# Attention stages of a two-layer transformer block: PSUM banks by the batch's parity, items moved at the seams of a step, diagonal masks

### What does this kernel compute?

```
x = x + tanh(g_xattn[0]) * xattn0(layernorm(x), ctx, ctx)      # stage A
x = x + tanh(g_ffn[0])   * bitlinear_ffn(layernorm(x))         # stage B
x = x + tanh(g_xattn[1]) * xattn1(layernorm(x), ctx)           # stage C
x = x + tanh(g_ffn[1])   * block(layernorm(x))                 # stages D and E
```

### What was edited?

Three edits, all in the attention stages.

1. **Banks** (A, C and D): the bank of slot u of a batch with parity n is (u + n) % 3, and the wait of slots 0 to 2 is worked out from the last slot of the other parity in the same bank. With n = 1 slots 0, 1, 2 wait for slots 13, 14, 15 of the batch before, with n = 0 for slots 14, 15, 13.
2. **Items**: in C, PR- goes ahead of x7 on PE, and ahead of s14 on DVE. In D, T1- goes ahead of x3 on PE and ahead of NM0 on DVE; p0 goes behind x3, p5 behind x5, p1 behind x6 and p2 behind x7 on PE, and ACT follows. The order of the items among themselves on PE, without the blocks, is the same as before in both stages, so each keeps its work bank.
3. **Masks** (D): the mask matmul covers only the 2 x 128 columns of the tile on the diagonal, in every slot. The columns beside the diagonal are first written by the products.

```
-    "C": "x0 p0 NM1- x1 ... x5 OT- x6 v0 NM0 x7 PR- T0",
+    "C": "x0 p0 NM1- x1 ... x5 OT- x6 v0 NM0 PR- x7 T0",
-    "C": "s0 s1 ... s12 s13 s14 s15 NM1 PR- T0",
+    "C": "s0 s1 ... s12 s13 PR- s14 s15 NM1 T0",
-MHA_PE = "x0 NM1- T0- x1 v1- x2 p3 x3 T1- p0 x4 p4 p5 x5 OT- p1 x6 NM0 p2 x7 v0 PR-"
+MHA_PE = "x0 NM1- T0- x1 v1- x2 p3 T1- x3 p0 x4 p4 x5 p5 OT- x6 p1 NM0 x7 p2 v0 PR-"
-MHA_ACT = "... p0 t8 t9 p4 p5 t10 t11 OT- p1 t12 t13 NM0 p2 t14 t15 v0"
+MHA_ACT = "... p0 t8 t9 p4 t10 t11 p5 OT- t12 t13 p1 NM0 t14 t15 p2 v0"
-MHA_DVE = "... R1 s6 s7 NM0 s8 s9 T1- N s10 s11 PX- s12 s13 s14 s15 NM1 PR-"
+MHA_DVE = "... R1 s6 s7 T1- NM0 s8 s9 N s10 s11 PX- s12 s13 s14 s15 NM1 PR-"
...
+            def bank(n, u):
+                return (u + n) % 3
+
+            def before(n, u):
+                if u > 2:
+                    return u - 2
+                return max(p for p in range(16) if bank(1 - n, p) == bank(n, u)) - 15
...
-                    done = 16 * b + (u - 2 if u > 2 else (0, -2, -1)[u])
+                    done = 16 * b + before(n, u)
...
-                    mm(out, self.IDB[:], MASKQ[:, t, None, 0:keys].broadcast_to((P, 2, keys)), start=True, stop=False, skip_group_check=True)
+                    mm(out[:, :, keys - P:keys], self.IDB[:], MASKQ[:, None].broadcast_to((P, 2, P)), start=True, stop=False, skip_group_check=True)
...
-                    mm(out, self.IDB[:], MASKK[:, None, 0:S - first].broadcast_to((P, 2, S - first)), start=True, stop=False, skip_group_check=True)
+                    mm(out[:, :, 0:P], self.IDB[:], MASKK[:, None].broadcast_to((P, 2, P)), start=True, stop=False, skip_group_check=True)
```

More of the change, by code:

```diff
@@ L36 @@
     "A": "x0 NM1- v1- x1 p0 T1- x2 p1 x3 OT- x4 p2 x5 NM0 v0 x6 PR- x7 T0",
-    "C": "x0 p0 NM1- x1 p1 x2 p2 x3 v1- x4 p4 T1- p3 x5 p5 OT- x6 v0 NM0 x7 PR- T0",
+    "C": "x0 p0 NM1- x1 p1 x2 p2 x3 v1- x4 p4 T1- p3 x5 p5 OT- x6 v0 NM0 PR- x7 T0",
 }
@@ L44 @@
     "A": "s0 s1 s2 s3 s4 s5 T1- s6 s7 NM0 s8 s9 N p2 s10 s11 s12 s13 PR- s14 s15 NM1 T0",
-    "C": "s0 s1 s2 s3 s4 s5 p2 s6 s7 NM0 s8 s9 T1- s10 s11 p5 N s12 s13 s14 s15 NM1 PR- T0",
+    "C": "s0 s1 s2 s3 s4 s5 p2 s6 s7 NM0 s8 s9 T1- s10 s11 p5 N s12 s13 PR- s14 s15 NM1 T0",
 }
-MHA_PE = "x0 NM1- T0- x1 v1- x2 p3 x3 T1- p0 x4 p4 p5 x5 OT- p1 x6 NM0 p2 x7 v0 PR-"
-MHA_ACT = "t0 t1 NM1- t2 t3 v1- R t4 t5 p3 t6 t7 p0 t8 t9 p4 p5 t10 t11 OT- p1 t12 t13 NM0 p2 t14 t15 v0"
-MHA_DVE = "s0 s1 R0 s2 s3 T0- s4 s5 R1 s6 s7 NM0 s8 s9 T1- N s10 s11 PX- s12 s13 s14 s15 NM1 PR-"
+MHA_PE = "x0 NM1- T0- x1 v1- x2 p3 T1- x3 p0 x4 p4 x5 p5 OT- x6 p1 NM0 x7 p2 v0 PR-"
+MHA_ACT = "t0 t1 NM1- t2 t3 v1- R t4 t5 p3 t6 t7 p0 t8 t9 p4 t10 t11 p5 OT- t12 t13 p1 NM0 t14 t15 p2 v0"
+MHA_DVE = "s0 s1 R0 s2 s3 T0- s4 s5 R1 s6 s7 T1- NM0 s8 s9 N s10 s11 PX- s12 s13 s14 s15 NM1 PR-"
 class Kernel:
@@ L520, in exps @@
                         filled(act, s, "v1-")
-                    s_.activation(EX[:, t], st_bank[t % 3], ACT.Exp).then_inc(exp_done, 1)
+                    s_.activation(EX[:, t], st_bank[bank(n, t)], ACT.Exp).then_inc(exp_done, 1)
                 def raw_half(s, x):
@@ L790, in scores @@
                     for k, (x, y) in enumerate(PARTS):
-                        i = mm(sc_bank[u % 3], QS[rows, n, x, m, t * P:(t + 1) * P], KE[rows, n, y].rearrange("p e k -> p (e k)"),
+                        i = mm(sc_bank[bank(n, u)], QS[rows, n, x, m, t * P:(t + 1) * P], KE[rows, n, y].rearrange("p e k -> p (e k)"),
                                start=k == 0, stop=k == 2, skip_group_check=True)
@@ L935, in mha, with bank, before @@
             YB = sb("y", [P, 2, D])
-            MASKQ = sb("mask_q", [P, 2, S], BF16)
-            MASKK = sb("mask_k", [P, S], BF16)
+            MASKQ = sb("mask_q", [P, P], BF16)
+            MASKK = sb("mask_k", [P, P], BF16)
             POOL_HOLD = sb("pool_hold", [P, 1])
             POOL_DUMP = sb("pool_dump", [P, 12])
+            def bank(n, u):
+                return (u + n) % 3
+            def before(n, u):
+                if u > 2:
+                    return u - 2
+                return max(p for p in range(16) if bank(1 - n, p) == bank(n, u)) - 15
             sc_bank = [self.PS[:, k, :] for k in range(3)]
@@ L1195, in exps @@
                     cols = slice(512, 768) if k else slice(0, 512)
-                    s_.activation(EX[:, 4 * m + r, cols], st_bank[t % 3][:, 0:256 if k else 512], ACT.Exp).then_inc(exp_done, 1)
+                    s_.activation(EX[:, 4 * m + r, cols], st_bank[bank(n, t)][:, 0:256 if k else 512], ACT.Exp).then_inc(exp_done, 1)
                 def raw_half(s, x):
@@ L1289, in row_max @@
                 def row_max(s, u):
[L1290 removed]
+                    b, _, n = at(s, 1)
                     m, t, r = u // 8, u // 4 % 2, (u + 2) % 4
                     dve.wait_ge(sc_ready, 16 * b + u + 1)
[L1293 removed]
+                    v.tensor_reduce(NM[:, :, t, r, m], sc_bank[bank(n, u)][:, 0:512 if t else 256].rearrange("p (e k) -> p e k", e=2),
                                     AX.X, ALU.max, negate=True).then_inc(sc_used, 1)
@@ L1474, in scores_t @@
                     first = c * P
-                    out = st_bank[u % 3][:, 0:2 * (S - first)].rearrange("p (e q) -> p e q", e=2)
-                    mm(out, self.IDB[:], MASKK[:, None, 0:S - first].broadcast_to((P, 2, S - first)), start=True, stop=False, skip_group_check=True)
+                    out = st_bank[bank(n, u)][:, 0:2 * (S - first)].rearrange("p (e q) -> p e q", e=2)
+                    mm(out[:, :, 0:P], self.IDB[:], MASKK[:, None].broadcast_to((P, 2, P)), start=True, stop=False, skip_group_check=True)
                     yield
```

20 lines of the change are left out of this document (9 added, 11 removed).

### Where does the old version spend its time?

The page is one execution under the profiler, slowest core; times in us unless marked ns, Lnnn a source line. Parts: engine busy times, 40 slices in busy tenths (PEclk is TensorE's granted clock), DMA queues, the critical chain, the costliest instruction groups (busy, mean ns, idle before and its releaser), DMA issues. The chain is left out here.

```text
span 4603.5 us, 87631 instructions
## 1 busy us (share of the span) xinstructions
PE 4004.7 (87%) x29003; PEld 2732.5 (59%) x29034; DVE 2843.5 (62%) x6892; ACT 2020.1 (44%) x3627; POOL 992.5 (22%) x1840
## 2 busy tenths in 40 slices
PE   5999999554555999999979999999989999999999
PEld 3555555233333555555545555555568888888888
DVE  5666666699996777777755666666643333333333
ACT  2555555355553555545544555555432222222222
POOL 3444344000001223323223444444310000000000
PEclk8999999766666999999988999999999999999999
DMA  2000000000000000000000000000020000000000
GB/s 92 12 11 11 9 11 8 24 0 0 0 0 15 10 9 9 11 9 9 7 9 10 19 18 18 15 17 18 24 81 28 15 27 14 27 14 27 14 28 14
DMA packets 79347, 80.23 MB, mean 17 GB/s; under 512 B 4880, under 2 KB 76560, under 8 KB 79248
## 3 DMA queue, kind: packets, MB, share of 16 engines
q1 hardware_dynamic: 79248, 78.91, 5.5%
HBM read 53.73 MB, written 25.17 MB: 17 GB/s over the span
## 5 line engine op out<-in xcount | busy, mean ns | idle before, releaser
L621 DVE TENSOR_REDUCE a_neg_max<-psum 128x2 f32<-128x512 f32 x512 | 329.3, 686 | 187.9 <-PE psum L791 186.6
L1293 DVE TENSOR_REDUCE d_neg_max<-psum 128x2 f32<-128x256 f32 (+1 forms) x512 | 261.5, 553 | 279.6 <-PE psum L1456 277.5
L621 DVE TENSOR_REDUCE c_neg_max<-psum 128x2 f32<-128x512 f32 x512 | 329.0, 685 | 137.5 <-PE psum L791 136.6
L521 ACT ACTIVATE c_exps<-psum 128x512 f32<-128x512 f32 x512 | 277.9, 595 | 246.9 <-PE psum L813 246.9
L521 ACT ACTIVATE a_exps<-psum 128x512 f32<-128x512 f32 x512 | 277.9, 595 | 206.1 <-PE psum L813 205.8
L1196 ACT ACTIVATE d_exps<-psum 128x512 f32<-128x512 f32 (+1 forms) x512 | 223.2, 488 | 284.2 <-PE psum L1483 284.1
L2312 PE MATMUL psum<-e_hidden_l,e_e_l_high 128*128 128x512 f32 x1024 | 321.0, 395 | 0.0
L791 PE MATMUL psum<-c_k_by_parity,c_q_high_low 32*128 32x512 f32 x1536 | 289.5, 445 | 5.2 <-DVE c_neg_max L621 5.2
L810 PE MATMUL psum<-a_q_by_parity,a_k_stationary 32*128 32x512 f32 x1536 | 270.7, 432 | 23.2 <-ACT a_exps L521 22.5
L791 PE MATMUL psum<-a_k_by_parity,a_q_high_low 32*128 32x512 f32 x1536 | 266.1, 435 | 10.1 <-DVE a_neg_max L621 10.0
L810 PE MATMUL psum<-c_q_by_parity,c_k_stationary 32*128 32x512 f32 x1536 | 265.3, 440 | 3.6 <-ACT c_exps L521 2.8
(11 more groups left out here) (375 smaller groups left out, 10336.5 us busy)
## 6 DMA issues: line engine op xcount, KB each, us to landing
x_all<-in_x_dram SPq DMA_DIRECT2D x4, 2048.0 KB, 15.8
a_ctx<-in_ctx_t_dram SPq DMA_DIRECT2D x32, 256.0 KB, 2.7
c_ctx<-in_ctx_t_dram SPq DMA_DIRECT2D x32, 256.0 KB, 2.7
x_rows<-d_x SPq DMA_DIRECT2D x32, 256.0 KB, 2.2
...
```

Source lines behind the costliest of these rows:

```text
L521: s_.activation(EX[:, t], st_bank[t % 3], ACT.Exp).then_inc(exp_done, 1)
L621: v.tensor_reduce(NM[:, :, t, r, m], sc_bank[u % 3].rearrange("p (e k) -> p e k", e=2), AX.X, ALU.max, negate=True).then_inc(sc_used, 1)
L1293: v.tensor_reduce(NM[:, :, t, r, m], sc_bank[u % 3][:, 0:512 if t else 256].rearrange("p (e k) -> p e k", e=2), AX.X, ALU.max, negate=True ...
```

### What were the times without the change?

| | us |
|---|---|
| median of 3 runs (lowest to highest) | 4608.29 (4605.59 to 4613.78) |
| the profiled execution | 4605.38 |
| its span, first to last instruction | 4603.5 |
| PE busy in the span | 4004.7 (87%) |
| DVE busy | 2843.5 (62%) |
| ACT busy | 2020.1 (44%) |
| POOL busy | 992.5 (22%) |

### What happened to the run time?

The edit saved 0.82% of the run time.

The changed kernel takes 4571.25 us (median of 4 runs, 4570.35 to 4574.87) against 4609.95 for the kernel before on the same chip: a ratio of 0.9918, 95% interval [0.9901, 0.9935]. The forecast was 4557, in a range from 4515 to 4592. The profiled execution took 4572.15 us.

What follows compares the result with a forecast made beforehand. PE was taken as the fullest engine, a stage lasting PE's work plus its waits. Masks -53, T1- wait -26, C +28, A and clock 0 gave -51 us from 4605.4; with 2.9 for the median, 4557, range 4515 to 4592.

Steps and rivals of the forecast that it cites:

- the clock: Stretches of PE at 1.2 GHz in A, C and D: net change set at 0, 15 us either way.
- Masks in D: Narrower mask matmuls on PE in stage D: 0.105 us saved per wide mask, 1.7 a step, 53 us in all.
- T1- in D: PE's p4 waiting for DVE's division in D: 0.9 of 1.5 us a step goes, 26 us in all.
- the new wait: In D, x5's fourth mask waits for s8 behind NM0: between 0.3 and 0.8 us a step, 0.5 taken.
- clock falls at every seam: Rival: one gathered gap before NM1- brings a 1.7 us low-clock stretch at each A and C seam; 4627 us, chance 0.04.
- C's chain: Seam in C: NM0's end to NM1- grows from 7.12 to 8.05 us through DVE's order, 0.93 a step, +28 us.
- the rival in which NM1 stays at 2.23: Rival: DVE's NM1 in C keeps 2.23 us instead of A's 1.46, costing 23 us more; 4580 us, chance 0.12.
- C breaks even: Rival: DVE's chain in C is shorter than in A, or PR-'s wait for v0 is hidden; 4529 us, chance 0.14.
- A: Seam in A: the 22.5 us of waits move from x0 to NM1-, step unchanged, 0 us; ends -30 and +5.
- The statements of what would be wrong: Wrong if C is shorter, A shorter by over 10 us, or D loses under 60 or over 100 us.
- The waits at the seam in C at 2.5 us a step or more: Expected sign in the changed profile: PE's seam waits in C that long, including PR- waiting for ACT's read-out of v0.

Runs made afterwards that it cites:

- e5: Changed kernel with v0 ahead of x6 on PE and of t12 on ACT in C, and D's masks wide again: 4599.86 us, ratio 0.9980.
- e6: Changed kernel with C's item order as before and, in D, DVE's NM0 behind s8 and s9: 4503.77 us, ratio 0.9779.
- e4: Changed kernel with p0's transposes in C written three times, and D's items in the old order with narrow masks: 4589.07 us, ratio 0.9952.
- e2: Changed kernel with the bank rule taken back in all three stages, items and masks still changed: 4569.45 us, ratio 0.9927.
- e3: Kernel before with the bank rule alone: 4606.94 us, ratio 0.9988.
- e9: e6 with, in C, T0 ahead of PR- on DVE and NM1- ahead of p0 on PE and ACT: 4502.04 us, ratio 0.9768.
- e8b: Changed kernel with C's PE order as before (x7 PR-), DVE's residual sum still ahead of s14: 4600.55 us, ratio 0.9982.

### Why the prediction came near

The forecast was 51 us of gain, and the profiled executions differ by 33. The mechanisms that were named are there, in D and in the chain of C. That the total came as near is in part luck: the clock, put at 0, took some 16 us off D and put about as much on C.

**Masks in D: right.** 53 us were worked out, 53.3 measured (e5 against e6), 1.72 a step for 1.7.

**T1- in D: right in mechanism, a little off in size.** p4's wait is gone, and the new wait is where it was put, at the fourth mask of x5, in every step. Steps of D at full clock: 28.48 before, 27.28 with the items alone, 26.00 with both, 25.56 without NM0's wait. Less the masks' 1.72, the change took 2.48 - 1.72 = 0.76 a step, where 0.9 was predicted. Two terms differ. Of p4's 1.5 only 1.2 was to be had, 28.48 - 27.28, though then nothing waits. And the new wait costs 0.44 by its removal, where 0.5 was taken. (The steps of that sum gave 2915.70 - 2914.93 = 0.77; 0.5 was a choice within the bounds.)

**The clock: the term that was mis-sized.** It stood at 0, 15 either way, for all three stages. As a total that holds, by stage it doesn't. In D ten of 28 steps had been longer by 1.6, and none is now: -16. In C 13 of 28 are 1.7 longer, 22 us, where three were before, together 6: +16. The last two steps of C, where the clock is low in both kernels, grew by another 6 (41.9 to 47.8). Of these the clock has up to 3.5, since behind the 28 full steps it was low for 17.1 us instead of 10.2; e4's end, with a low clock for the same 17.1, is nearly as long. So the signs nearly cancel. The rival "clock falls at every seam" named the mechanism, the price of 1.7 and the gap before NM1-, but took A and C alike. It came true in half the seams of C, and in A six full steps were longer for five before, though NM1- waits 1.4 in every second step there. The Trainium skill's page "TensorE: Matmul & The Clock Gate", section "A second HAM failure mode: psum-queue depth-cycling", tells of small idle gaps between groups of matmuls, with cycling through PSUM banks, that make the clock go up and down. C agrees as far as the gaps go: with the gap filled, the 13 steps with a low clock become none (e4). That the order of the banks has a part in it isn't shown (e2, e3). And a gap doesn't always do it: e9 waits 1.51 or 1.33 before NM1- in every step, and only two of 28 hold a low stretch.

**C's chain: right.** Chain 8.1 for 8.05, PR-'s wait 0.48 for 0.5, NM1 1.58 for 1.46; so the rival in which NM1 stays at 2.23 was wrong, and "C breaks even" too. A step at full clock grew from 27.36 to 28.45 on the mean of both parities, 1.1 for 0.93. (The longer kind, 28.57, is read from e2 and e4.) Over 28 steps that is 31 us, where 0.93 gives 26. (e4's 33.2 over before, 896.1 less 862.9, is this, less the 6 of before's three low stretches, plus 8 for a longer end of the stage.)

**A: right.** 763.8 and 763.5; the wait moved from x0 to NM1-. e3 and e2 show that the bank rule doesn't move the length of a step at full clock.

**The statements of what would be wrong.** D lost 87 and C grew, inside what was set. "The waits at the seam in C at 2.5 us a step or more" did not come out in the list of waits: 37.8 + 15.4 us are 1.8 a step. NM1- waits 1.56 in one step and 1.0 in the next, and the rest hides in x0, as shown above: from NM0's end to NM1- are 8.1 us, of which PE's own work is 5.2 (before's 7.04 less its waits of 1.80), which leaves 2.8 of waiting. The step of D is 2.48 shorter at full clock, for 2.6. The parts as measured: D -53 - 21 - 16 = -90, against -87 for the stage; C +31 + 16 + 6 = +53, against +56; A 0. The stages together give -31, and the profiled executions differ by 33. The few us between the parts and the stages lie in the opening and last steps.

What stays open is what decides over a low stretch. The changed kernel, e2 and e8b have about the same idle time of PE in C, 76 to 80 us in the list of waits, and 13, 4 and 26 steps with a low clock in their profiled executions. The longest single gap doesn't order them either: p4 in D waits 1.5 us in the kernel before, with ten low steps, and 1.7 in e4, with five.
